# Ten more idle matmuls ahead of the first gate product, and one square moved ahead of a copy

**Profiler page.** The page is one execution under the profiler, slowest core; times in us unless marked ns, Lnnn a source line. Parts: engine busy times, 40 slices in busy tenths (PEclk is TensorE's granted clock), DMA queues, the critical chain, the costliest instruction groups (busy, mean ns, idle before and its releaser), DMA issues.

```text
span 115.3 us, 1705 instructions; the slowest of 8 cores (113.7 to 115.3 us)
## 1 busy us (share of the span) xinstructions
PE 82.5 (72%) x524; PEld 52.5 (46%) x527; DVE 95.6 (83%) x155; ACT 65.2 (57%) x199; POOL 73.6 (64%) x100
## 2 busy tenths in 40 slices
PE   5978996726997565874446684963995599696970
PEld 4746884303654421421212261642993355355760
DVE  5389689999979999999999999984989786299800
ACT  4269582898088766374865304644077662445471
POOL 2504476976959987769968663699915722235651
PEclk9999999995589999999999999999599656999998
DMA  3962210001010000000000000000000000000011
GB/s 94 232 231 84 51 46 6 0 25 46 23 46 3 0 9 0 0 0 0 0 0 0 0 0 6 0 0 3 0 0 0 0 3 0 6 0 0 0 46 46
DMA packets 3081, 2.89 MB, mean 25 GB/s; under 512 B 512, under 2 KB 2688, under 8 KB 3072
## 3 DMA queue, kind: packets, MB, share of 16 engines
q1 hardware_dynamic: 3072, 2.78, 9.1%
HBM read 1.73 MB, written 0.26 MB: 17 GB/s over the span
## 4 chain that ended last, share of the span: by engine, by line
DVE 29%; PE 27%; issue 22%; ACT 11%; POOL 8%; POOLq 1%; DVEq 0%; ACTq 0%
PE bank L1048 25%; DVE bank L822 11%; DVE hh L830 5%; ACT av L483 4%; POOL rstd L367 2%; POOL ve L365 2%; DVE bank L930 1%; DVE xsc L926 1%; DVE rec L905 1%; PE bank L1268 1%; DVE sk L878 1%; DVE skv L878 1%; PE bank L1253 1%; DVE wk L900 1%; POOL hn L385 1%
## 5 line engine op out<-in xcount | busy, mean ns | idle before, releaser
L357 POOL TENSOR_TENSOR pp<-hh,crep 128x512 f32<-128x512 f32 x31 | 39.2, 1270 | 12.4 <-DVE hh L830 11.9
L830 DVE TENSOR_TENSOR_SCAN hh<-av,bank 128x512 f32<-128x512 f32 x32 | 38.6, 1210 | 0.0
L483 ACT ACTIVATE av<-bank,asc 128x255 f32<-128x255 f32 x64 | 26.8, 474 | 17.3 <-PE bank L1048 17.2
L1048 PE MATMUL bank<-du,sel 128*128 128x256 bf16 x104 | 18.6, 291 | 15.8 <-DVE hh L830 15.8
L822 DVE TENSOR_TENSOR bank<-bank,brep 128x512 f32<-128x512 f32 x32 | 21.8, 680 | 2.3 <-PE bank L1048 2.3
L1048 PEld LDWEIGHTS bank<-du,sel 128*128 128x128 bf16 x104 | 7.9, 101 | 28.4 <-DVE hh L830 21.6
L1048 PE MATMUL bank<-idle 128*128 128x512 bf16 (+1 forms) x44 | 11.1, 392 | 1.3 <-DVE idle L753 1.2
L1048 PE MATMUL bank<-pp,first 128*32 128x256 f32 x128 | 10.5, 405 | 1.5 <-DVE pp L839 1.5
L1048 PE MATMUL bank<-x2T,wmix 128*128 128x128 f32 (+1 forms) x36 | 7.8, 376 | 2.1 <-ACT x2T L602 2.1
L1048 PEld LDWEIGHTS bank<-x2T,wmix 128*128 128x128 f32 x36 | 6.5, 248 | 3.3 <-ACT x2T L602 2.7
L1048 PEld LDWEIGHTS bank<-idle 128*128 128x128 bf16 x47 | 5.2, 114 | 4.4 <-DVE idle L753 1.2
(11 more groups left out here) (165 smaller groups left out, 169.6 us busy)
## 6 DMA issues: line engine op xcount, KB each, us to landing
du<-part SPq DMA_DIRECT2D x24, 32.0 KB, 1.9
mat<-in_mats SPq DMA_DIRECT2D x1, 640.0 KB, 8.6
wq<-in_wq SPq DMA_DIRECT2D x1, 560.0 KB, 7.4
first<-in_first SPq DMA_DIRECT2D x1, 269.0 KB, 3.1
out_rows<-yo SPq DMA_DIRECT2D x4, 64.0 KB, 1.5
first<-in_first SPq DMA_DIRECT2D x1, 222.0 KB, 3.5
```

Source lines behind the costliest of these rows:

```text
L357: nc.gpsimd.tensor_tensor(seqs(pp[i % NH][:, :]), seqs(hh[i % NH][:, :]), slots(crep, i), ALU.mult).then_inc(read_g, 1)
L483: ins = nc.scalar.activation(a[:, k, 1:SEQ], dt[:, k, 1:SEQ], ACT.Exp, scale=asc[:, g:g + 1])
L830: nc.vector.tensor_tensor_scan(hh[i % NH][:, :], av[i % NB][:, :], bank[U_BANK[i % NU_BANK]][:, :], 0.0, ALU.mult, ALU.add).then_inc(state ...
L1048: return nc.tensor.matmul(o, lhsT, rhs, start=start, stop=stop, **kw)
```

**Old kernel.**

| | us |
|---|---|
| time, median of 3 (lowest to highest) | 117.25 (116.65 to 117.48) |
| profiled execution, its own time | 117.1 |
| span of its slowest core | 115.3 |
| spans of the eight cores | 113.7 to 115.3 |
| VectorE busy | 95.6 (83%) |
| TensorE busy | 82.5 (72%) |
| ScalarE busy | 65.2 (57%) |
| GpSimd busy | 73.6 (64%) |

**Reference program.**

```python
x = _layernorm(x + _L0_attn_ref(x, ...))       # selective state scan, 32 states a channel
x = _layernorm(x + _L0_ffn_ref(x, ...))        # fft, product, inverse fft
x = _layernorm(x + _L1_attn_ref(x, ...))       # time mix:
#   k, v, r = (x * mix + shifted x * (1 - mix)) @ Wk, Wv, Wr
#   out = (sigmoid(r) * (wkv / wk)) @ Wo       # wkv, wk: decayed sums of exp(k) * v and exp(k)
x = _layernorm(x + _L1_ffn_ref(x, ...))        # feed forward:
#   gate, up = fp4(x) @ fp4(w_gate), fp4(x) @ fp4(w_up)     # blocks of 16, 8 grid values
#   y = fp4(silu(gate) * up) @ fp4(w_down)     # 352 hidden channels
```

**Modification.** TensorE gets ten more idle matmuls: three more ahead of the time mix rows of unit 1, two between those of units 1 and 2, three between those of unit 2 and the transpose of unit 0's quantised rows, and two between this transpose and the gate product of tile 0. (The diff shows it as 6 + 2 + 3 + 2 in place of 3.) On ScalarE the square of tile 0's quotient goes ahead of the copy of unit 2's transposed rows.

```diff
@@ -728,8 +728,8 @@          (ScalarE)
             silu(1)
             xq_out(1)
             down_weights()
+            h_grid(0)
             xq_out(2)
-            h_grid(0)
             h_grid(1)
             silu(2)
             silu(3)
@@ -1311,10 +1311,13 @@       (TensorE)
             gate_product(2)
             gate_up_transposes()
+            keep_warm(6, Y_BANK[1])
+            time_mix_rows(1)
+            keep_warm(2, Y_BANK[1])
+            time_mix_rows(2)
             keep_warm(3, Y_BANK[1])
-            time_mix_rows(1)
-            time_mix_rows(2)
             xq_transpose(0)
+            keep_warm(2, Y_BANK[1])
             gate_up(0)
             gate_up(1)
             xq_transpose(1)
```

**Estimate beforehand.** The end was taken to hang on TensorE's clock and ScalarE's queue order. TensorE gains 2.2 us on eight passes and about 0.5 on transposes; about 2.1 us reach the end, giving 115.2 us, range 113.9 to 116.8.

**Effect.** Faster: a run takes 1.5% less time than it did.

The changed kernel took 115.39 us (median of 4, 115.15 to 115.49) against 117.37 us for the kernel before, measured beside it: ratio 0.9853, 95% interval 0.9819 to 0.9886. That is 1.7 us off the end, with an interval of 1.3 to 2.1. Every ratio in this document is taken over fast runs alone (the kernel before also had one slow run, at 119.03 us), so it is not quite the quotient of the two medians. The slowest core's span went from 115.3 to 113.3 us.

A forecast was written before the change was run, and what follows sets the result against it.

The forecast's parts named there:

- The clock is low from about 90.7 to 97.3 us: TensorE on the slowest core before the change: granted clock 0.50, the 1.2 GHz level, over that stretch.
- The idle matmuls land in gaps of 0.5 to 1.2 us: Ten idle matmuls, 0.21 us each, 2.1 us in all, fit gaps where TensorE waits for VectorE or ScalarE.
- The fills cost nothing: On TensorE ahead of the gate products: the ten idle matmuls cause next to no delay.
- The eight passes take 2.84 us: TensorE's gate and up products of tiles 0 and 1: 5.06 us falls to 2.84, gaining 2.2 us.
- The transposes behind them: TensorE's transposes following the gate and up products: about 0.5 us more gained.
- Not all of it reaches the end, about 2.1 us do: From tile 2's hidden product VectorE has a closed chain to 109.1 us, so about 2.1 us come off the end.
- tile 2's hidden product: On VectorE: comes near 99.7 us instead of 101.87.
- GpSimd's quotient of tile 1 ends at 98.8 us: GpSimd, following VectorE's stretches for tiles 0 and 1: quotient done about 98.8 us, square and tile 2's silu 99.7.
- The reordering alone is worth 0.45 us: ScalarE's swap of tile 0's square, made without the idle matmuls: about 0.45 us in sum.
- The clock falls all the same, a little later: Rival: clock falls under the gate products, fills take 0.4 us each, about 117.5 us; no chance of its own given.

**Why the prediction was right, and where a term was off.**

The main cause is TensorE's clock. Before, the granted clock was 0.50 (1.2 GHz) from about 90.5 to 97.3 us on the slowest core. The mixed values of two of these stretches (bounds, length, busy us of TensorE, its weight loads, VectorE, ScalarE and GpSimd, granted clock) place the fall and the return:

```profile
88.00:89.00 1.00, 0.69 (x4) 0.50 (x4) 0.92 (x2) 0.50 (x3) 0.73 (x3) 1.00 0.00 0
89.00:90.00 1.00, 0.49 (x2) 0.30 (x2) 0.93 (x4) 0.70 (x3) 0.76 (x2) 1.00 0.00 0
90.00:91.00 1.00, 0.53 (x2) 0.29 (x2) 0.93 (x4) 0.50 (x3) 0.33 (x2) 0.73 0.00 0
...
97.00:98.00 1.00, 0.81 (x6) 0.60 (x5) 0.74 (x2) 0.51 (x3) 0.36 (x1) 0.85 0.00 0
```

In the 3.5 us ahead of the fall (87.0 to 90.5) the engine was busy for 1.3 us. With idle work in those gaps the clock stayed at 1.00 (2.4 GHz), and the eight passes of the gate and up products of tiles 0 and 1 went from 5.06 to 2.64 us. With the ten idle matmuls alone the kernel took 115.26 us against 117.12 (ratio 0.9825); with the reordering on ScalarE alone 116.47 us (0.9949); with the ten cut to 16 columns each, so that they do hardly any work, 116.60 us (0.9931), the same as the reordering alone within its interval. So the main gain comes from the work done in the gaps, not from the order of the queues nor from the number of instructions.

Point by point:

- The forecast was 115.2 us. Measured were 115.39 us against 117.37 and, when the change was run once more, 115.62 against 117.25.
- "The clock is low from about 90.7 to 97.3 us": it fell at about 90.5. "The idle matmuls land in gaps of 0.5 to 1.2 us": those gaps were 0.87, 0.53, 0.77 and 0.47 us in the kernel before. Neither error bears on the sum.
- "The fills cost nothing": right. They lie where TensorE waited anyway; the first gate product starts at 91.54 us, before at 91.64.
- "The eight passes take 2.84 us": they took 2.64. The term was scaled up from four passes. The first four take 1.46 us (91.54 to 93.00) and the next four add only 1.18, so the length of four must not be doubled. The 0.2 us did not reach the end, as TensorE did not set it here. The transposes behind them gave back 0.36 us (1.13 before, 0.77 after) where 0.5 was expected.
- "Not all of it reaches the end, about 2.1 us do": right in its mechanism and a little high in size. The trace has 2.0 us, the ratios of the two measurements 1.7 and 1.6 us, and 2.1 us is the edge of the first one's interval. TensorE gained 2.4 us on the eight passes. But tile 0's hidden product could hardly move (94.88 to 94.76 us), because VectorE was quantising rows until then. The gain comes in at tile 2's hidden product (101.87 to 99.88 us), and every stage behind it keeps its distance, down to a span 2.0 us shorter (13.4 us from there to the end in both kernels).
- "GpSimd's quotient of tile 1 ends at 98.8 us": it ended at 98.97, since it took 1.05 us and not 0.79. This is the term that was missed, and with it tile 2's hidden product came at 99.88 us where 99.7 was forecast. VectorE's rounding of tile 0, brought forward by the reordering, now overlaps it and starts first, and GpSimd's operation is stretched. The trace of before already had such a pair, one tile later: rounding first, quotient 0.97 us. In the kernel with the idle matmuls alone GpSimd starts first, the stretch falls on VectorE's rounding (1.10 instead of 0.53 us), and tile 2's hidden product comes 4.85 us after tile 0's instead of 5.12, on every core.
- "The reordering alone is worth 0.45 us": measured 0.6 us (ratio 0.9949, 0.9922 to 0.9976) while the clock is low. What the prediction did not say is that it brings nothing once the clock is up: with the ten idle matmuls alone the ratio was 0.9825, with the reordering added 0.9853 and 0.9860. The transposed rows of unit 2 are then ready for their copy within about 0.1 us of tile 0's quotient being ready for its square, neither waits long for the other, and the order decides only who is stretched. It does help a core whose clock falls for part of the products: with the reordering the distance from tile 0's to tile 2's hidden product stayed at 5.12 or 5.13 us while the eight passes took up to 4.17 us, and without it the distance was 5.48 at 3.86 us.
- "The clock falls all the same, a little later": this did not happen with the whole filling. It is what happened with only the three idle matmuls ahead of the time mix rows: 116.17 us (0.9925), where one core kept 1.00 throughout and the seven others fell between 89 and 93 us.

The Trainium skill, on its page "TensorE: Matmul & The Clock Gate", section "What's actually happening", says that "the default state is throttled, and activity releases the throttle". The trace of before agrees: 0.50 came after the 3.5 us in which TensorE was busy for 1.3, and 1.00 came back at 97.3 us, with the engine busy without a gap since 91.64.

The Trainium skill, on its page "SBUF — State Buffer", section "SBUF: two separate sides", says that VectorE and GpSimd share a port pair under an exclusive lock, which the later one waits out, when the VectorE operation has two SBUF inputs and GpSimd's reads SBUF. That is so for these two (the rounding reads the square and the quotient), and by that rule they, 0.53 and 0.79 us alone, would need an estimated 1.32 us together. The traces show the later one stretched, in either order, but both done in 1.18 us (97.79 to 98.97) and 1.17 us (98.55 to 99.72). The measurement decides: the later one is stretched by 0.26 or 0.57 us, about 0.15 us less than a full wait. That the ports are the cause is not shown by a run of its own; the runs show that the stretch follows the order of the starts.

**What to carry to other kernels.**

- A low granted clock is paid where real matmuls run, but what brings it down is how little TensorE did ahead of them (1.3 us of work in 3.5 us here). Put idle work into the gaps next to the products, sized so that it ends before the operand arrives. Here the seven idle matmuls in the 3 us ahead of the first gate product were enough (ratio 0.9862), and the three before them were not needed. Three in the earlier gap were not enough (0.9925), though it stays open whether the place or the smaller number was to blame.
- Look at all cores. The same program may keep its clock on one core and lose it on another, and the slowest sets the time. Ask also how long it stays low: a core that lost its clock for part of the products could still arrive on time.
- When two changes go in together, time each by itself and beside the other: the reordering gained 0.6 us by itself and nothing visible beside the idle matmuls.

**What was not expected of the hardware.**

- Matmuls of zeros in bf16, whose result nobody reads, hold the clock of the fp32 work behind them: 2.64 us for eight passes after seven of 512 columns, 5.06 us on the slowest core after ten of which each had 16 columns.
- The length of the longest gap does not tell whether the clock falls. In the kernel before, no gap of the slowest core between 87 and 90.5 us was longer than 0.87 us, and the clock fell. With the seven later idle matmuls, core 6 kept its clock through 1.94 us idle at a stretch and 2 us (86 to 88) with 0.74 us of work. With the three earlier ones, core 5 worked 0.71 us in the same 2 us and 0.49 us in the next 1.3, and fell at 89.3 us.
- In the kernel before, five of eight cores needed 5.06 or 5.07 us for the eight passes and three needed 3.86 to 4.33. Core 5, whose clock came back at 94 us, had a span of 113.7 us against 115.3 for the slowest, and 5.48 us between the two hidden products against 6.99, so most of the change's gain could be read from the spread of the cores before anything was changed. Its chain of waits:

```profile
91.55 3.85 PE bank L1048 x8
```
